# A gather table kept as three exact bfloat16 parts, and its products as three bfloat16 matmuls

### Which function is being tuned?

```python
xn = _layernorm(x, axis=-1)
msg = feat[src]                                   # feat is xn
agg = jax.ops.segment_sum(msg, dst, num_segments=n)
h_neigh = agg / jnp.maximum(deg, 1.0)[:, None]
out = feat @ W_self + h_neigh @ W_neigh + b
...
x = x + _L1_gnn_ref(xn, ...) + _L1_mix_ref(xn[None], ...)[0]
x = x + _L1_ffn_ref(_layernorm(x, axis=-1)[None], ...)[0]
```

### What was edited?

The third table holds each number as three bfloat16 parts side by side (1536 bytes a row instead of 1024). VectorE makes them from the product in PSUM: the rounded value, the rounded remainder, and what is left. In the pass the one-hot matrices are bfloat16 too, and each visit makes three bfloat16 products that accumulate in PSUM in place of one float32 product. Its results go round three banks (0, 1, 5) in place of two; two of the six parts of the first layer of the mixing network move from bank 5 to bank 2, with waits moved to suit. `pair(x)` gives the half bank of visit x.

```diff
--- before.py
+++ after.py
@@ -156,7 +156,8 @@
         gtmp = gates[:, T * NE:2 * T * NE]
         gsml = sb("gsml", [P, 2 * T])
         ps = [ctx.enter_context(nc.psum_tensor(f"ps{b}", [P, 512], F32)) for b in range(8)]
-        table = [dram(f"table{n}", [T * P, D]) for n in range(3)]
+        table = [dram(f"table{n}", [T * P, D]) for n in range(2)]
+        table3 = dram("table3", [T * P, 3 * D], BF16)
         src_pad, dst_pad = dram("src_pad", [CHR, P], I32), dram("dst_pad", [CHR, P], I32)
         at_dram = dram("at_dram", [CHR], I32)
         h_sorted = dram("h_sorted", [ZERO + P, HID])
@@ -1344,7 +1345,8 @@
         gw = U[:, 3084:3092].rearrange("p (c n) -> p c n", c=2)
         gbr, lower = U[:, 3092:3096], U[:, 3096:3112]
         bend, spread = U[0:NG + 1, 3328:3584], U[0:NG + 1, 3584:3840]
-        hot = [U[:, 3840 + 512 * q:3840 + 512 * (q + 1)] for q in range(4)]
+        hot = [U[:, 3840 + 256 * q:3840 + 256 * (q + 1)].bitcast(BF16) for q in range(4)]
+        row3 = [(rows if u < 10 else work)[:, u % 10 * 384:(u % 10 + 1) * 384].bitcast(BF16) for u in range(15)] + [U[:, 4864:5248].bitcast(BF16)]
         gws = U[:, 5888:6912].rearrange("p (c n) -> p c n", c=2)
         c_row, W2 = U[:, 6912:7424], U[:, 7424:7936]
         m_row, m_xT, m_h, m_hT = (U[:, 7936 + q * D:7936 + (q + 1) * D] for q in range(4))
@@ -1361,6 +1363,8 @@
         yg = [rows[:, b * D:(b + 1) * D] for b in range(YG)]
         x3 = [rows[:, YG * D + b * (D + 1):YG * D + (b + 1) * (D + 1)] for b in range(4)]
         xT3 = [small[:, b * D:(b + 1) * D] for b in range(2)]
+        stage = [rows[:, b * 384:(b + 1) * 384].bitcast(BF16) for b in range(4)]
+        rest = [small[:, 2 * D + b * D:2 * D + (b + 1) * D] for b in range(2)]
         s_fw = sem("f_weights")
         N_FW = 3 + 3 * NG + NG + 5 + 3
         with nc.Block() as block:
@@ -1368,6 +1372,8 @@
             row, gr = (Step(sem("h_" + n), 4) for n in "row gr".split())
             pc, ya = Step(sem("h_pc"), YG), Step(sem("h_ya"), YG)
             s_yg = [sem(f"h_yg{b}") for b in range(YG)]
+            s_tabs = [sem(f"h_tab{b}") for b in range(4)]
+            s_sp = sem("h_split")
             s_w, s_sl, s_n, s_nf, s_one, s_tab, s_bs, s_k = (sem("h_" + n) for n in "w sl n nf one tab bs k".split())
 
             @block.sync
@@ -1396,7 +1402,13 @@
                 sp.wait_ge(s_k, 4)
                 for e in range(NG):
                     ld(ew2[:, e, 64 * (e % 2):64 * (e % 2) + 64], A["L1_ffn_eW2"][e])
-                to_table(sp, 2, tb, s_tab)
+
+                def s_t(t, b):
+                    sp.wait_ge(*tb.after(t))
+                    sp.dma_start(table3[bass.ds(t * P, P), :], stage[b]).then_inc(s_tabs[b], 16)
+                tiles(sp, (s_t, 0), unroll=4)
+                for b in range(4):
+                    sp.wait_ge(s_tabs[b], 16 * ((T - 1 - b) // 4 + 1))
                 sp.wait_ge(s_fw, N_FW * 16)
 
             @block.gpsimd
@@ -1485,12 +1497,22 @@
                 def v_xt(t, b):
                     v.wait_ge(*tp.after(t))
                     v.wait_ge(*mm.room(t))
-                    v.tensor_copy(xT3[b], ps[b][:, 0:D]).then_inc(xt.sem, 1)
+                    v.tensor_copy(xT3[b % 2], ps[b % 2][:, 0:D]).then_inc(xt.sem, 1)
+
+                split = Chain(v, s_sp, 3)
 
                 def v_tb(t, b):
+                    w = ps[2 + b % 2][:, 0:D]
+                    hi, mid, lo = (stage[b][:, q * D:(q + 1) * D] for q in range(3))
+                    split.tile(t)
                     v.wait_ge(*mm.after(t))
-                    v.tensor_copy(ACC[:, col(t)], ps[2 + b][:, 0:D]).then_inc(tb.sem, 1)
-                tiles(v, (v_xt, 0), (v_tb, 1))
+                    if not isinstance(t, int) or t >= 4:
+                        v.wait_ge(s_tabs[b], 4 * (t - b))
+                    split(v.tensor_copy(hi, w))
+                    split(v.tensor_tensor(rest[b % 2], w, hi, ALU.subtract))
+                    split(v.tensor_copy(mid, rest[b % 2]))
+                    v.tensor_tensor(lo, rest[b % 2], mid, ALU.subtract).then_inc(tb.sem, 1)
+                tiles(v, (v_xt, 0), (v_tb, 1), unroll=4)
 
 
 
@@ -1630,7 +1652,9 @@
         m_w, n_w = gsml[:, 0:8], gsml[:, 8:16]
         m_stats, n_stats = stats[:, :], newton[:, 0:6]
         def m_f1(k):
-            return ps[4][:, k * P:(k + 1) * P] if k < 4 else ps[5][:, (k - 4) * P:(k - 3) * P]
+            return ps[4][:, k * P:(k + 1) * P] if k < 4 else ps[2][:, (k - 4) * P:(k - 3) * P]
+
+        banks = [0, 1, 5]
 
         def f_l1(k):
             return ps[6][:, k * P:(k + 1) * P] if k < 4 else ps[7][:, (k - 4) * P:(k - 3) * P]
@@ -1654,7 +1678,7 @@
                     u = x % RING
                     if x >= RING and x % 2 == 0:
                         g.wait_ge(s_mv, (x + 2 - RING) // 2)
-                    g.indirect_dma_start(out=rows[:, u * D:(u + 1) * D], out_offset=None, in_=table[2],
+                    g.indirect_dma_start(out=row3[u], out_offset=None, in_=table3,
                                          in_offset=bass.IndirectOffsetOnAxis(ap=src_idx[:, x:x + 1], axis=0)).then_inc(s_gr[u // 2], 16)
 
             @block.scalar
@@ -1744,11 +1768,12 @@
                     if x % 4 == 0:
                         pe.wait_ge(s_hotv if Q % 2 else s_hota, Q // 2 + 1)
                     if x % 2 == 0:
-                        if x >= 4:
-                            pe.wait_ge(s_av, x - 2)
+                        if x >= 2 * len(banks):
+                            pe.wait_ge(s_av, x + 2 - 2 * len(banks))
                         pe.wait_ge(s_gr[u // 2], x // RING * 32 + 32)
-                    ins = pe.matmul(ps[x // 2 % 2][:, x % 2 * D:(x % 2 + 1) * D], hot[Q % 4][:, x % 4 * P:(x % 4 + 1) * P],
-                                    rows[:, u * D:(u + 1) * D], start=True, stop=True)
+                    for k in range(3):
+                        ins = pe.matmul(pair(x), hot[Q % 4][:, x % 4 * P:(x % 4 + 1) * P],
+                                        row3[u][:, k * D:(k + 1) * D], start=k == 0, stop=k == 2)
                     if x % 2 == 1:
                         ins.then_inc(s_mv, 1)
 
@@ -1770,6 +1795,8 @@
                     if q == 0 and has(na):
                         pe.wait_ge(*row.after(na))
                         pe.wait_ge(*w2s.room(na))
+                        if b > 0:
+                            pe.wait_ge(s_gl, 6 * b)
                         pe.transpose(ps[2][:, 0:P], m_row[:, 0:P], ident[:, :])
                         pe.transpose(ps[2][:, P:D], m_row[:, P:D], ident[:, :]).then_inc(tp.sem, 1)
                     if q == 1 and has(f):
@@ -1804,8 +1831,8 @@
                         ins.then_inc(gm.sem, 1)
                     if q == 8 and has(b):
                         pe.wait_ge(*hx.after(b))
-                        if b > 0:
-                            pe.wait_ge(s_gl, 6 * b)
+                    if q == 10 and has(na) and has(b):
+                        pe.wait_ge(*w2s.after(na))
                     if q in (8, 9, 10) and has(b):
                         ins = first_mix(b, (2 * q - 16, 2 * q - 15))
                         if q == 10:
@@ -1863,7 +1890,7 @@
                             acc = ACC[:, bass.ds(held["cols"][y % RING], D)]
                             if y > 0:
                                 v.wait_ge(s_av, y)
-                            v.tensor_tensor(acc, acc, ps[x // 2 % 2][:, y % 2 * D:(y % 2 + 1) * D], ALU.add).then_inc(s_av, 1)
+                            v.tensor_tensor(acc, acc, pair(y), ALU.add).then_inc(s_av, 1)
                     if x % 8 == 4 and x // 4 + 2 < VIS // 4:
                         one_hot(x // 4 + 2)
```

### Where does the old version spend its time?

The page is one execution under the profiler, slowest core; times in us unless marked ns, Lnnn a source line. Parts: engine busy times, 40 slices in busy tenths (PEclk is TensorE's granted clock), DMA queues, the critical chain, the costliest instruction groups (busy, mean ns, idle before and its releaser), DMA issues. The chain is left out here.

```text
span 4399.6 us, 60597 instructions
## 1 busy us (share of the span) xinstructions
PE 3381.6 (77%) x14922; PEld 2538.2 (58%) x14923; DVE 2382.9 (54%) x8134; ACT 1823.6 (41%) x4575; POOL 2699.5 (61%) x2858
## 2 busy tenths in 40 slices
PE   0876676676665778777777867948699999999998
PEld 0444444444444455555555546846477777777777
DVE  5434444444443555565656542234477777777776
ACT  2244444444443444444444411112255555555554
POOL 5037777777776777777777730030476667666663
PEclk9967877878787888888889878978799999999999
DMA  4133333333334344444434325441233333333331
GB/s 106 61 121 111 111 111 111 111 111 111 111 111 139 115 123 120 122 123 120 123 119 124 119 78 199 152 128 63 80 109 101 101 101 101 100 101 101 100 102 54
DMA packets 220972, 484.55 MB, mean 110 GB/s; under 512 B 56629, under 2 KB 118004, under 8 KB 220550
## 3 DMA queue, kind: packets, MB, share of 16 engines
q0 software_dynamic: 139296, 386.65, 30.4%
q1 hardware_dynamic: 81382, 94.59, 6.7%
HBM read 416.70 MB, written 64.34 MB: 109 GB/s over the span
## 5 line engine op out<-in xcount | busy, mean ns | idle before, releaser
L1657 POOL DMA_INDIRECT rows<-table,src_idx x880 | 845.2, 960 | 392.5 <-issue 218.5
L720 POOL DMA_INDIRECT rows<-table,src_idx x880 | 836.2, 950 | 268.1 <-issue 266.0
L945 POOL DMA_INDIRECT rows<-table,src_idx x880 | 835.7, 950 | 267.9 <-issue 250.1
L814 DVE TENSOR_TENSOR AR<-AR,ps 128x256 f32 x880 | 370.5, 421 | 592.8 <-PE ps L771 530.0
L1070 DVE TENSOR_TENSOR AR<-AR,ps 128x256 f32 x880 | 370.1, 421 | 347.1 <-PE ps L1004 269.9
L1750 PE MATMUL ps<-rows,AR 128*128 128x256 f32 x1760 | 539.2, 392 | 9.0 <-issue 6.3
L1004 PE MATMUL ps<-rows,work 128*128 128x256 f32 x1168 | 382.8, 453 | 108.0 <-DMA rows<-table,src_idx 90.2
L1866 DVE TENSOR_TENSOR AR<-AR,ps 128x256 f32 x880 | 369.3, 420 | 175.9 <-PE ps L1750 100.2
L771 PE MATMUL ps<-rows,work 128*128 128x256 f32 x880 | 318.1, 489 | 169.4 <-DMA rows<-table,src_idx 151.0
L1004 PEld LDWEIGHTS ps<-rows,work 128*128 128x128 f32 x1168 | 243.4, 227 | 205.0 <-issue 122.4
L771 PEld LDWEIGHTS ps<-rows,work 128*128 128x128 f32 x880 | 187.3, 238 | 272.4 <-issue 143.1
(11 more groups left out here) (485 smaller groups left out, 6713.5 us busy)
## 6 DMA issues: line engine op xcount, KB each, us to landing
rows<-table,src_idx POOLq DMA_INDIRECT x2640, 2.8
AR<-h_sorted SPq DMA_DIRECT2D x56, 512.0 KB, 3.6
table<-AR SPq DMA_DIRECT2D x147, 128.0 KB, 1.7
AR<-in_L_ffn_Wd SPq DMA_DIRECT2D x8, 1024.0 KB, 12.5
y_sorted<-work SPq DMA_DIRECT2D x56, 128.0 KB, 1.7
XN<-in_x SPq DMA_DIRECT2D x4, 1536.0 KB, 16.0
AR<-in_x SPq DMA_DIRECT2D x4, 1536.0 KB
out_x<-XN SPq DMA_DIRECT2D x48, 128.0 KB
```

Source lines behind the costliest of these rows:

```text
L720: g.indirect_dma_start(out=rows[:, u * D:(u + 1) * D], out_offset=None, in_=table[0], in_offset=bass.IndirectOffsetOnAxis(ap=src_idx[:, x: ...
L814: v.tensor_tensor(acc, acc, pair(y), ALU.add).then_inc(s_av, 1)
L945: g.indirect_dma_start(out=rows[:, u * D:(u + 1) * D], out_offset=None, in_=table[1], in_offset=bass.IndirectOffsetOnAxis(ap=src_idx[:, x: ...
L1657: g.indirect_dma_start(out=rows[:, u * D:(u + 1) * D], out_offset=None, in_=table[2], in_offset=bass.IndirectOffsetOnAxis(ap=src_idx[:, x: ...
```

### What were the times without the change?

| what | value |
| --- | --- |
| time, median of three | 4404.0 us (4395.91 to 4404.72) |
| the profiled execution | 4401.34 us, span 4399.6 us |
| TensorE, VectorE, ScalarE, GpSimd busy over the span | 77%, 54%, 41%, 61% |
| gathers of the third pass start | 3136.1 to 4339.9 us |
| TensorE in that pass (slices of the page) | nine tenths or more busy, clock 0.9 or more granted |
| TensorE in the first two passes (slices of the page) | six to seven tenths busy, clock mostly 0.7 to 0.8 |
| VectorE in the third pass (slices of the page) | seven tenths busy |

### Did it help?

The edit hardly moved the run time (-0.4%).

The changed kernel takes 4385.79 us (median of five, 4381.79 to 4391.88) against 4404.72 us for the kernel before in the same comparison: 0.996 of it, 95% interval 0.9945 to 0.9975. That is 19 us less, where 75 were forecast. The profiled execution spans 4383.3 us.

The account below looks back on a forecast made before the run. The prediction took TensorE to bound the third pass, with the gathers close beneath. Gains of 75 us there and 10 in the drain, less 10 in the table stage, made 75 us less: 4328 us, range 4285 to 4385.

Parts of the forecast that it names:

- TensorE bounds the third pass: Third pass: TensorE, clock fully granted and over nine tenths busy, sets the time; gathers wait 141.1 us for its products.
- the floor of the gathers: Third pass without its opening 32.9 us: GpSimd's gathers alone would take 1104 to 1113 us, against 1205 us.
- Three products free 0.2 us a visit: Third pass: three bfloat16 products cost 0.4 us a visit instead of 0.61, freeing about 180 us over 880 visits.
- Two thirds to nine tenths of 95 us arrive: Third pass: that share of the 95 us is granted as gain, say 75 us, since other limits come next.
- The lower clock of TensorE: Third pass: named with VectorE, three quarters busy, as what comes next and limits the gain; no size of its own.
- Longer rows hardly slow a gather: Third pass, GpSimd: row length hardly matters to a gather, 950 ns at 1 KB and 998 at 4 KB.
- The table stage costs 10 us: Table stage: four VectorE operations of about 0.42 us replace one, partly within VectorE's 49.5 us wait: plus 10 us.
- The drain: End of the third pass, behind the last gather: shrinks by perhaps 10 us.
- The slower side: Third-pass products: a bfloat16 record costs a float32 one's 0.31 us, 264 us more, about 4670 us; chance of slower 0.10.

### Why was the prediction wrong?

The cause of the measured outcome: the third pass was paced by results of VectorE that TensorE waits for in the fixed order of both engines, far more than by TensorE's own work. The cheaper products took about 97 us of busy time from TensorE there; its busy time in the pass fell by 82 us, as other matmuls ran a little longer, the pass became 20 us shorter, and 62 us turned into idle time, nearly all of it waits for VectorE. In 800 us of the pass TensorE's waits for three small results of VectorE, those of the feed-forward network's gate, rose from 41.6 to 83.9 us, while its idle time in all rose by 45 us.

**"TensorE bounds the third pass": this step failed.** The prediction read it from a busy share of over nine tenths and from gathers that waited for products. The gathers did wait for products, but the products waited for VectorE. With the additions on VectorE cut to half their columns and TensorE's work untouched, the kernel before fell by 67 us (ratio 0.9847) and the changed kernel by another 82, down to a pass of 1110 us, the floor of the gathers, which is what they take when they hardly wait for anything (the prediction's 1104 to 1113 was right), with TensorE busier than in the changed kernel (185 of 200 us against 178). With two of the three products left out, about 190 us of TensorE's time at the full clock, the changed kernel fell by 26 us only; TensorE's busy time in the pass fell by 125 us, at a granted clock of 0.92 after 0.97. So a microsecond saved on TensorE was worth some 0.1 to 0.2 (19 of 97, 26 of 190), and one saved on VectorE 0.6 to 0.7 (82 of 118, 67 of 118). Moving two pieces of VectorE's work ahead within their steps, with all work kept, gave 34 us on the changed kernel and 28 on the one before. TensorE was close behind, all the same: with halved additions the kernel before came to 97% busy (1099 of 1138 us) and stopped 28 us short of the gathers' floor. The Trainium skill (Perfetto Trace Analysis, "Identifying the Most-Contended Engine") says that the busy share of matmuls is not a good measure of how close TensorE is to its roofline, because matmuls are pipelined; the traces agree in so far as TensorE was 93% busy in the pass before (1120 of 1204 us), and with halved additions the same matmuls fitted into a pass 66 us shorter.

**"Three products free 0.2 us a visit": mis-sized by two.** The prediction priced a bfloat16 product between a float32 record of 4 columns (0.13 us) and one of 256 (0.31 us) by their busy times and took 0.4 us for three. The busy time of three is 0.50 us, against 0.61 for the two float32 records; from start to start it is 0.33 against 0.43. The saving is 0.10 to 0.11 us a visit. It would have been enough all the same: the pass before lay 94 us above the gathers' floor, and with VectorE's additions halved the cheaper products did reach that floor, so this is not why the gain was small.

**"Two thirds to nine tenths of 95 us arrive": failed with the first step.** VectorE was named as what comes next, but at three quarters busy it was taken to have room. It has room on average (594 of 800 us busy), yet its result comes late at two or three points of nearly every tile, and TensorE's later products stand behind these points. A share of busy time says nothing of that; the list of what TensorE waits for did, since its longest waits named VectorE before the change too. The lower clock of TensorE, named beside VectorE, did come, but little of it: 0.97 over the pass after 0.99.

**Longer rows hardly slow a gather: this held.** The gathers of the pass were 844.7 us busy with 1536-byte rows and 845.2 with 1024-byte rows. (The 998 ns at 4 KB, from which the prediction took it, belong to a scatter that writes rows to HBM, and not to a gather.)

**"The table stage costs 10 us": it cost 0.5.** VectorE's extra three operations fitted beside TensorE's work, 216.6 us against 216.1 to the first gather. **The drain** after the last gather was to shrink by 10 us; it went from 59.7 to 58.3 us. As to the sum itself, 4404 less 75 is 4329 and not 4328, on which nothing hangs.

**The slower side**, in which a bfloat16 record costs what a float32 one does, did not come: three records cost less than two of float32. The bank part of the change can be left out of the account: with two banks and the old waits the changed kernel took 4375.38 us, 0.9944 (0.9927 to 0.996) of the kernel before, against 0.996 (0.9945 to 0.9975) with three.

Open is how the two engines' holds add up point by point. Only two of the three waits were moved, one of them with little effect on its own wait in the changed kernel, and no run moved the third or gave TensorE another order. No run held the clock either, so its share in the runs with a lower one is not measured.

### What carries over to other kernels?

An engine that is over nine tenths busy may still be paced by another one, as TensorE was here by VectorE, if both run a fixed order of work and need each other's results several times in a step: before pricing a saving, look at what that engine waits for, and at who waits for its products and what those waited for. A cheap test is to halve the suspected partner's work and see whether the time moves. Where such a lock-step is found, try to put the small operations that the other engine needs at the head of their step; here that gave 28 to 34 us with no work saved, while cutting the products by a quarter gave 19. How much the other engine is then worth can change: here the cheaper products gave 32 us once the additions were halved.

### What was not expected of the hardware?

The records of a matmul overlap: a product of 256 columns has a mean of 276 ns in bfloat16, and three of them hold the engine for 0.33 us in all. Costs are read from start to start, or from the busy sum of a group, not from the mean of one.

VectorE's addition of 128 x 128 took 286 ns where 128 x 256 took 420, so half the columns saved a third.

With one product a visit TensorE was 152 to 162 of 200 us busy and its granted clock was 0.91 to 0.98 in these stretches, between its two levels on average; with three it was 0.97 to 1.00, at the upper one, 2.4 GHz, nearly all the time. At float32 it was 0.99 to 1.00.
